# One block for prologue, attention and last stage, with the last stage's first batch woven into the end of attention

**Trace summary.** One profiled execution on the slowest core, in us unless ns is written; L12 is line 12 of the kernel. 1 busy time (PEld: TensorE's weight loads), 2 busy tenths in 40 slices (PEclk: granted clock), 3 DMA queues, 4 the chain that ended last, 5 costly groups with the idle time before them and its releaser, 6 DMA issues. The chain is left out here.

```text
span 1183.0 us, 21540 instructions
## 1 busy us (share of the span) xinstructions
PE 1105.5 (93%) x8000; PEld 997.8 (84%) x8000; DVE 895.3 (76%) x1866; ACT 772.9 (65%) x1387; POOL 486.7 (41%) x591
## 2 busy tenths in 40 slices
PE   4899999999999999999999999999999746999997
PEld 3788888888888888888888888888888745999997
DVE  5577788778877887787778777867787586878885
ACT  4577777777777777777777777777777653444443
POOL 0254456455544554555455545545554500000000
PEclk9999999999999999999999999999999877999999
DMA  4000000010010000000000000000000122243332
GB/s 142 1 1 10 28 10 14 11 32 10 10 27 11 10 9 28 10 10 10 28 9 11 10 28 10 10 11 28 10 10 11 45 71 82 93 139 112 103 117 64
DMA packets 29466, 41.00 MB, mean 35 GB/s; under 512 B 1456, under 2 KB 19120, under 8 KB 29360
## 3 DMA queue, kind: packets, MB, share of 16 engines
q1 hardware_dynamic: 29360, 39.59, 10.2%
HBM read 27.00 MB, written 12.58 MB: 33 GB/s over the span
## 5 line engine op out<-in xcount | busy, mean ns | idle before, releaser
L592 PE MATMUL X<-L_s,T_s 128*128 128x128 f32 (+3 forms) x1920 | 278.5, 303 | 5.7 <-issue 5.7
L592 PEld LDWEIGHTS X<-L_s,T_s 128*128 128x128 f32 x1920 | 266.6, 191 | 16.0 <-issue 5.9
L458 POOL TENSOR_SCALAR prob<-prob,inv 128x512 f32<-128x512 f32 (+1 forms) x248 | 265.7, 1090 | 9.5 <-DVE inv L907 9.5
L517 PE MATMUL X<-xT,W 128*128 128x512 f32 x960 | 236.5, 398 | 6.6 <-PEq L126 6.5
L517 PEld LDWEIGHTS X<-xT,W 128*128 128x128 f32 x960 | 178.0, 190 | 46.3 <-issue 7.1
L729 ACT ACTIVATE gate<-X 128x1024 f32<-128x1024 f32 (+1 forms) x96 | 84.8, 883 | 129.6 <-PE X L592 129.6
L883 DVE SCALAR_TENSOR_TENSOR gate<-gate,X 128x1024 f32<-128x1024 f32 (+1 forms) x96 | 99.5, 1038 | 75.8 <-ACT gate L729 75.8
L737 ACT ACTIVATE prob<-prob,least 128x512 f32<-128x512 f32 (+3 forms) x256 | 141.2, 562 | 6.7 <-DVE least L895 6.7
L448 POOL TENSOR_SCALAR_AFFINE_SELECT T_s<-T_s 128x512 fp32r<-128x512 f32 x128 | 112.5, 901 | 77.4 <-DVE T_s L876 77.4
L876 DVE TENSOR_TENSOR T_s<-X,T_s 128x1024 fp32r<-128x1024 f32 (+1 forms) x96 | 97.5, 1043 | 49.1 <-ACT T_s L715 49.0
L440 POOL TENSOR_SCALAR_AFFINE_SELECT tanh_l<-tanh_l 128x256 f32<-128x256 f32 (+1 forms) x96 | 46.4, 499 | 211.0 <-ACT tanh_l L707 210.8
(11 more groups left out here) (77 smaller groups left out, 1868.2 us busy)
## 6 DMA issues: line engine op xcount, KB each, us to landing
xb<-in_L_attn_x SPq DMA_DIRECT2D x16, 512.0 KB, 4.1
heads_out<-o_s SPq DMA_DIRECT2D x32, 256.0 KB, 2.2
f_o_in<-heads_out SPq DMA_DIRECT2D x8, 1024.0 KB, 5.7
f_xres<-in_L_attn_x SPq DMA_DIRECT2D x8, 512.0 KB, 4.8
out<-f_y SPq DMA_DIRECT2D x8, 512.0 KB, 3.2
w_raw<-in_L_attn_W_qkv SPq DMA_DIRECT2D x6, 512.0 KB, 6.8
tanh_l<-in_L_ffn_w_gate SPq DMA_DIRECT2D x1, 768.0 KB, 4.3
tanh_l<-in_L_ffn_w_up SPq DMA_DIRECT2D x1, 768.0 KB, 4.9
```

The lines of the kernel that those rows point to most:

```text
L458: last = pool.tensor_scalar(v, v, inv[:, h, w - 1:w], None, ALU.mult)
L517: last = pe.matmul(out, sh.W[:, a, k, cols], xT[:, c, k, :], start=(n == 0), stop=(n == 3 * KD - 1))
L592: last = pe.matmul(both[:, h, at:at + (J + 1) * P], T_s[:, h, a, to:to + P], L_s[:, h, c, WIDE[J + 1]:WIDE[J + 1] + (J + 1) * P], start=(J ...
```

**Old kernel.**

| what | value |
|---|---|
| median of three runs | 1185.25 us (1185.08 to 1185.79) |
| the profiled execution's own time | 1184.78 us |
| its span in the trace | 1183.0 us |
| TensorE busy (share of the span) | 1105.5 us (93%) |
| VectorE busy | 895.3 us (76%) |
| ScalarE busy | 772.9 us (65%) |
| GpSimd busy | 486.7 us (41%) |
| mean granted TensorE clock | 0.983 |
| TensorE's first projection | 18.00 us |
| TensorE's first product of the last stage | 988.54 us |

**Task.**

```python
# x: (8, 512, 256) float32; W_qkv (3072, 256), W_out (256, 512) float32
# w_gate, w_up (768, 256), w_down (256, 768) int32
xn = _layernorm(x)
# attention: 8 heads of 64
qu, ku, vu, qc, kc, vc = (xn @ W_qkv.T), split and by head
term1 = where(causal_mask, 0, (qc / 8) @ vu.T)
lookahead = where(causal_mask, 0, sigmoid((qu / 8) @ ku.T))
Su = term1 @ lookahead.T
scores = where(causal_mask, -max, (qc / 8) @ kc.T - silu(Su))
attn_out = (softmax(scores) @ vc) @ W_out.T
# ffn
h = silu(xn @ (w_gate / 127).T) * (xn @ (w_up / 127).T)
out = x + attn_out + h @ (w_down / 127).T
```

**Modification.** The three blocks become one, `layer`. Semaphores take the place of the blocks' ends, and tiles of attention are used again for the prologue's raw weights and for the last stage's tiles. The integer weights and W_out are copied at the start into a tensor in DRAM, in the layout of their places, and are loaded from there in the last pair's step, each straight into its low part's place. ScalarE and VectorE split them within that step; one pass that made floats of the integers is gone. The scan of the three low parts for the flag stands in that step as well. After it TensorE computes the scores of the last pair and the product with the values of the pair before (`drain`), reads the flag, and works through the first batch of the last stage with the rest of the last pair in between (`ffn_first`). The last pair's probabilities are normalised by GpSimd in place of VectorE. The remaining seven batches keep their order.

```diff
-        self.W = sb("W", [P, 2, KD, 6 * INNER], F32R)
+        self.W_plain = sb("W", [P, 2, KD, 6 * INNER], F32)
+        self.W = self.W_plain[:, :, :, :].bitcast(F32R)
...
-def attention(nc, x, w_gate, w_up, w_down, W_out, sh, heads_out):
+def layer(nc, x, W_qkv, w_gate, w_up, w_down, W_out, w_copy, sh, heads_out, out):
...
+        flat_tanh = tanh_l[:, :, :].rearrange("p h c -> p (h c)")
+        flat_gate = gate[:, :, :].rearrange("p h c -> p (h c)")
+        flat_prob = prob[:, :, :].rearrange("p h c -> p (h c)")
+        flat_T = T_s[:, :, :, :].rearrange("p h a c -> p (h a c)")
+        flat_L = L_s[:, :, :, :].rearrange("p h a c -> p (h a c)")
+        W_raw = {t: flat[:, i * 1024:(i + 1) * 1024].rearrange("p (k c) -> p k c", k=KD)
+                 for t, flat, i in ((QU, flat_tanh, 0), (KU, flat_tanh, 1), (VU, flat_gate, 0), (QC, flat_gate, 1),
+                                    (VC, flat_prob, 0), (KC, flat_prob, 1))}
+
+        placed = [v[:, :, :, :].rearrange("p a k c -> p a (k c)") for v in (sh.gate_w, sh.up_w, sh.down_w, sh.out_w)]
+
+        act_s = flat_tanh[:, 0:1024].rearrange("p (n c) -> p n c", n=2)
+        xres = flat_tanh[:, 1024:2048].rearrange("p (n d) -> p n d", n=TT)
+        y_s = flat_prob[:, 0:1024].rearrange("p (n d) -> p n d", n=TT)
+        o_in = flat_gate[:, 0:2048].rearrange("p (n c) -> p n c", n=OT)
+        h_s = [v[:, 0:HT * SEQ].rearrange("p (n c) -> p n c", n=HT) for v in (flat_T, flat_L)]
+        oin_s = [v[:, :, :, :].rearrange("p a b c -> p (a b) c") for v in (qc_s, kc_s)]
...
                 if part == LAST and q == 3:
-                    sp.wait_ge(L_ready, after(LAST_G, 2))
-                    load_weight(0, raw_int.bitcast(I32), w_gate)
-                    load_weight(1, raw_out, W_out)
-                    sp.wait_ge(w_low, 1)
-                    load_weight(2, raw_int.bitcast(I32), w_up)
+                    sp.wait_ge(proj_filled, proj_count(LAST_G, KC))
+                    sp.wait_ge(v_filled, LAST_G + 1)
+                    for n in range(4):
+                        sp.wait_ge(w_copied[n], 16)
+                        sp.dma_start(placed[n][:, LOW, :].bitcast(F32 if n == 3 else I32), w_copy[n]).then_inc(w_loaded[n], 16)
...
+            def copy_weights():
+
+                for n, src in enumerate((w_gate, w_up, w_down, W_out)):
+                    to = w_copy[n].rearrange("p (n d) -> p n d", d=src.shape[1])
+                    sp.dma_start(to, src.rearrange("(n p) d -> p n d", p=P)).then_inc(w_copied[n], 16)
...
+            first_ln.load(sp, x, 0)
+            for t in W_ORDER:
+                sp.dma_start(W_raw[t], W_qkv[:, t * INNER:(t + 1) * INNER].rearrange("(k p) c -> p k c", p=P)) \
+                  .then_inc(W_loaded[t], 16)
+            copy_weights()
+            batches(lambda b, part: run_steps(b, part, step))
+            sp.wait_ge(xT_low, BATCH * KD)
+            ffn_ln.load(sp, x, 1)
+            sp.wait_ge(L_ready, after(LAST_G, 2))
+            load_xres(0)
+            sp.wait_ge(low_max_taken, 3)
+            sp.dma_start(low_row[:, :], low_max[:, :]).then_inc(low_max_gathered, 16)
+            sp.wait_ge(scores_emptied, after(LAST_G, 2))
+            load_o(0)
             store_o(LAST_G - 1, 0)
-            sp.wait_ge(w_low, 3)
-            load_weight(3, raw_int.bitcast(I32), w_down)
-            sp.wait_ge(low_max_taken, 3)
-            sp.dma_start(low_row, low_max[:, :]).then_inc(low_max_gathered, 16)
             store_o(LAST_G, 1)
-            sp.wait_ge(o_stored[0], 16 * BATCH * PAIRS // 2)
-            sp.wait_ge(o_stored[1], 16 * BATCH * PAIRS // 2)
+            batches(ffn)
+            store_y(BATCH - 1)
+            sp.wait_ge(y_stored, 16 * BATCH)
...
             mask_silu(LAST_G, 2)
+            for j in range(3):
+                norm(LAST_G, j)
+            batches(ffn)
...
+            def turn_first_x():
+                pe.wait_ge(ident_ready, 1)
+                pe.wait_ge(first_ln.done, 1)
                 for k in range(KD):
                     for n in range(TT):
-                        last = pe.transpose(XT[k][:, n * P:(n + 1) * P], xb[:, n, k * P:(k + 1) * P], sh.ident[:, :])
-                    last.then_inc(xT_filled, 1)
+                        last = pe.transpose(double[0][:, k, n * P:(n + 1) * P], xb[:, n, k * P:(k + 1) * P], ident[:, :])
+                    last.then_inc(x_turned, 1)
+
+            def first_project(t):
+                pe.wait_ge(W_split, W_ORDER.index(t) + 1)
+                project_into(bank("proj", t)[:, :], t, 0)
+
+            def first_values():
+                pe.wait_ge(W_split, W_ORDER.index(VC) + 1)
+                values_into(bank("V", 0), 0, 0)
...
+            def drain():
+
+                g = LAST_G + 1
+                pe.wait_ge(PT_low, after(LAST_G - 1, 1))
+                pe.wait_ge(silu_done, after(LAST_G, 0))
+                scores(LAST, BATCH, 0, g, 0, double[2])
+                pe.wait_ge(PT_low, after(LAST_G - 1, 0))
+                scores(LAST, BATCH, 0, g, 1, double[0])
+                pe.wait_ge(silu_done, after(LAST_G, 2))
+                scores(LAST, BATCH, 0, g, 2, double[1])
+                pe.wait_ge(PT_low, after(LAST_G - 1, 2))
+                attend(LAST, BATCH, 0, g, double[3])
+
+            def ffn_first(products):
+
+                g = LAST_G + 1
+                pe.wait_ge(w_low, 2)
+                for m in range(5):
+                    gate_up(0, m, products)
+                pe.wait_ge(scores_emptied, after(LAST_G, 0))
+                turn_probs(LAST, BATCH, g, 0, double[2])
+                pe.wait_ge(o_copied, 2 * LAST_G)
+                turn_probs(LAST, BATCH, g, 1, double[3][:, 0, :])
+                gate_up(0, 5, products)
+                pe.wait_ge(hidden_done, 5)
+                turn_probs(LAST, BATCH, g, 2, double[0])
+                pe.wait_ge(w_low, 4)
+                down(0, 0, products)
+                down(0, 1, products)
+                attend(LAST, BATCH, 1, g + 1, double[3])
+                project_o(0, 0)
+                down(0, 2, products)
+                ffn_x(1)
+                project_o(0, 1)
+                project_o(0, 2)
+                down(0, 3, products)
+                project_o(0, 3)
...
+            turn_first_x()
+            pe.wait_ge(x_split, KD)
+            first_project(QU)
+            first_project(KU)
+            first_project(VU)
+            first_values()
+            first_project(QC)
+            first_project(KC)
+            batches(lambda b, part: run_steps(b, part, step))
+            drain()
...
+            def high_weights(n):
+                act.wait_ge(w_loaded[n], 16)
+                raw = placed[n][:, LOW, :].bitcast(F32 if n == 3 else I32)
+                act.activation(placed[n][:, HIGH, :], raw, ACT.Copy).then_inc(w_high, 1)
...
+            def ffn_first():
+                exp_of(LAST_G, 0)
+                copy_o_low(LAST_G - 1, double[3])
+                exp_of(LAST_G, 1)
+                tanh_of(0, 0)
+                exp_of(LAST_G, 2)
+                tanh_of(0, 1)
+                high_h(0, 0)
+                tanh_of(0, 2)
+                high_h(0, 1)
+                tanh_of(0, 3)
+                high_h(0, 2)
+                tanh_of(0, 4)
+                high_h(0, 3)
+                high_PT(LAST_G, 0, double[2])
+                high_PT(LAST_G, 1, double[3][:, 0, :])
+                tanh_of(0, 5)
+                high_PT(LAST_G, 2, double[0])
+                high_h(0, 4)
+                high_o(0, 0)
+                high_h(0, 5)
+                high_o(0, 1)
+                copy_o_low(LAST_G, double[3])
+                high_o(0, 2)
+                high_o(0, 3)
+                high_ffn_x(1)
...
+                tanh_of_L(g, 1)
+                tanh_of_L(g, 2)
+                high_L(g, 1)
+                if part == LAST and q == 3:
+                    high_weights(0)
+                if ahead:
+                    high_proj(g + 1, QU, par)
+                high_T(g, 2)
+                if back1:
+                    exp_of(g - 1, 0)
+                if part == LAST and q == 3:
+                    high_weights(1)
+                if ahead:
+                    high_proj(g + 1, KU, par)
+                if back1:
+                    exp_of(g - 1, 1)
+                high_L(g, 2)
+                if part == LAST and q == 3:
+                    high_weights(2)
+                if ahead:
+                    high_proj(g + 1, VU, par)
+                if q == 2:
+                    high_xT(part, b)
+                if part == LAST and q == 3:
+                    high_weights(3)
...
+            def take_low_max(n):
+
+                dve.wait_ge(w_low, n + 1)
+                dve.tensor_reduce(low_max[:, n:n + 1], placed[n][:, LOW, :].bitcast(F32), mybir.AxisListType.X, ALU.max,
+                                  apply_absolute_value=True).then_inc(low_max_taken, 1)
+
+            def take_has_low():
+
```

(209 more changed lines are left out.)

577 lines of the change are left out of this document (214 added, 363 removed).

**Forecast.** TensorE was taken to bound both long stages, with idle time at two seams. From 1185.25 us, 13 us at the attention to last stage seam and 5 us at the start gave 1167 us; eight times in ten 1159 to 1176.

**Effect.** The edit saved 1.7% of the run time.

| | before | after |
|---|---|---|
| median | 1185.16 us (1184.44 to 1185.79, 4 runs) | 1164.81 us (1163.48 to 1166.38, 4 runs) |
| ratio after to before | | 0.9829, 95% interval 0.9812 to 0.9846 |
| span of the profiled execution | 1183.0 us | 1161.8 us |
| TensorE busy | 1105.5 us | 1102.6 us |
| mean granted TensorE clock | 0.983 | 0.991 |

The change is faster by 20.35 us (1.7%). TensorE does the same 8000 products; its busy time fell by 2.9 us, so nearly all of the 21.2 us between the two profiled spans is idle time that is gone.

What follows compares the result with a forecast made beforehand.

Steps and rivals of the forecast that it cites:

- The main cause: The change acts on the two seams where TensorE, which bounds both long stages, stands idle.
- The start: At the first projection: without the block's end projections start near 13, the first pair's product about 5 us sooner.
- The last stage's start: At the hand-over from attention: the last stage should start near 967, 21.5 us sooner than 988.54.
- the scores: In the last pair's drain: scores start near 958 to 959 instead of 953.8.
- What the first batch gives back: Last stage's first batch: last pair's turned probabilities and attend add about 5 us of TensorE, VectorE waits 3 to 4.
- this seam: Hand-over from attention to the last stage: net gain about 13 us.
- the two conversions of weights ahead of the last split of L: On VectorE in the last pair's step: 1.74 us per pass, so the sums start about 3.5 us later.
- The three scans: Ahead of the last two splits of turned probabilities, which the first drain product needs: 5.2 us.
- The rival, that the one block disturbs the steps: New tile placing loses 0.65 us in each of 32 steps (21 us), ending near 1188 us; chance of slower 0.05.

**Why the prediction was right.**

The forecast was 1167 us, 18 us less; measured were 1164.81 us, 20.4 us less. Sums are the products of the tables L and T, turned probabilities the softmax output transposed on TensorE, scores and attend the products with the keys and with the values; the weave is the last pair's remaining work done in between products of the last stage's first batch. Point by point:

- **The main cause.** What the change removes is idle time of TensorE at two seams between the kernel's blocks: products now run there. At the seam from attention to the last stage, TensorE's idle time from the last turned probabilities of the step to the second batch fell from 25.9 to 10.3 us, and its busy time from 37.8 to 34.8 us. Taking the change apart on the chip gives: putting back the one wait at the start costs 5.8 us, taking out the weave 8.7 us, and splitting the weights late in that unwoven kernel another 6.2 us; together 20.7 us, where the whole change measures 20.4 us. With weave and early split both out the kernel is still 5.5 us faster than before, as the start's 5.8 us would have it.
- **The start, forecast at 5 us.** It was 5.07 us in the trace (24.87 instead of 29.94 for the first pair's first product) and 5.8 us as the price of the wait alone. The reading was right: the projections need the split x and the first piece of W_qkv, not the end of a block.
- **The last stage's start, forecast 21.5 us sooner apart from the start's gain.** It was 27.17 us sooner, less 5.07 us of the start: 22.1 us. On the way there the scores too came where they were forecast, at 958.65 with the start's gain added back (forecast 958 to 959), and the flag was there in time: TensorE stood 0.45 us ahead of the first gate product.
- **What the first batch gives back, forecast at 8 to 9 us.** It was 7.2 us: the first batch took 31.13 us instead of 23.92. Its busy time grew by 4.1 us (forecast 5) and its idle time from 0.5 to 3.65 us (forecast 3 to 4 us more); the granted clock there was 1.00 against 0.94 before. So this seam gave 14.9 us where 13 were forecast. Of the 21.2 us between the profiled spans another 1.2 us lie in the seven later batches and are no effect of the change.
- **The step that missed in part: the two conversions of weights ahead of the last split of L, forecast to put 3.5 us on the path through the sums.** The size was right and the path incomplete. The sums came 3.74 us later within the step (19.07 us after its first product instead of 15.33). But with all conversions moved behind that split the sums came 3.8 us sooner and the kernel took 1164.76 us, the same. A second path of nearly the same length ran beside the sums: GpSimd normalises the pair before, and its eight passes took 12.98 us instead of 8.52 beside VectorE's conversions. In the change they ended at 943.03 and the first sums at 943.67; with the conversions moved they took 13.07 us, and the turned probabilities waited for them until 943.15. The prediction looked at the wait of the sums alone; that its time still came out there is luck, as the second path could as well have been the longer one. With conversions and scans out of the step altogether (the unwoven kernel that splits late) the scores started 29.5 us after the step's first product, in the change 37.5 us: the 8.0 us are near the 3.5 + 5.2 us of the forecast. No run took GpSimd alone off the pair before, so the share of each path is not shown.
- **The three scans, forecast at 5.2 us.** They took 5.06 us and stood where it was said: 6.18 us of idle time ahead of the scores. Their price at the end was smaller than their length: with conversions and scans moved the kernel took 1162.12 us, 2.6 us less than with the conversions alone moved.
- **GpSimd as the last pair's normaliser was not in the sum.** Unwoven it costs 3.6 us (1169.02 us with VectorE, 1173.61 us with GpSimd, beside kernels before of 1184.35 and 1185.30 us); the ratios give 3.0 us and the profiles 4.0 us. Woven, no product waited for it: the turned probabilities came among the gate products without a wait for GpSimd. That is why the weave looks worth 8.7 us against one unwoven kernel and 5.1 us against the better one. The woven kernel with VectorE as normaliser was not run.
- **The rival, that the one block disturbs the steps,** did not occur: from the first pair's product to the last pair's the kernel took 891.18 us, before 890.88.

TensorE's clock had a part: before, its granted clock was 0.69 of full speed from the last turned probabilities to the last stage, a mean over its two levels of 1.2 and 2.4 GHz, after two to ten microseconds of idle time ahead of each group; after, it was 1.00 in the woven batch. The 20 turned blocks of the last pair took 3.97 us before and 2.56 us (1.47 + 1.09) after. The page "TensorE: Matmul & The Clock Gate" of the Trainium skill, section "What's actually happening", says that the slow clock is the default state and that activity releases the engine from it. The trace agrees: 0.69 in the stretch with the gaps, 1.00 in the woven batch. The whole effect at the seam is 3.0 us of busy time, so it follows from the idle time and is not the main cause.

What stays open: what the copy of the weights in DRAM is worth by itself was not tried. The late splits in one block, with early loads and GpSimd as normaliser, were 5.5 us faster than before (3.4 to 7.5), no more than the start's 5.8 us; so the early load, the pass saved and the block's end bring at most about what GpSimd's slower normalising (3.6 us) takes.

**What to carry to other kernels.**

At the seam of two stages, list which operand each first product really needs: here the first projection needed the split x and one of six weight pieces, and the gate products needed nothing of attention's last pair, only weights, a flag and free banks. Work that is moved early into a full step must be priced on every engine that meets it, GpSimd's queue too, and not only at the next wait of TensorE. And a slow engine need not cost anything where independent products run meanwhile; here it cost 3 to 4 us as soon as they were gone.

**What the hardware showed that was not expected.**

GpSimd slows down beside VectorE's passes over two operands in SBUF: a scaling of 128x512 took 1.56 us before and 3.77 us beside two weight conversions of 128x1536 (3.72 us together); with all four conversions in a row, the eight passes together took 13.07 us, against 8.52 before and 8.51 where the conversions came later than the passes. ScalarE is not the cause: its own conversions ended at 934.74, and the pass of 128x384 from 935.34 still took 3.52 us instead of 1.25, beside VectorE's alone. The page "SBUF — State Buffer" of the Trainium skill, section "SBUF: two separate sides", says that a VectorE operation with two SBUF inputs and a GpSimd operation that reads SBUF share one port pair, which whichever starts first holds for its whole instruction while the other is blocked. The trace agrees that one gives way to the other and that GpSimd lost most: 4.5 us over 6.6 us of conversions, while the first conversion took 2.05 us instead of 1.76. Who started first cannot be read off so exactly: that conversion and GpSimd's pass of 930.05 to 931.59 overlap in the profile.

The granted clock of the same first steps differed between executions: from 25 to 35 us it was 0.86 in the unwoven kernel's profile and 1.00 in that of the unwoven kernel with VectorE as normaliser, and the first sums started at 41.87 and 38.95 us with the same work ahead of them. These 2.9 us are as much as some of the terms above, so between such profiles only the lengths of stretches compare, not times from their start. The seven later batches took 170.5 us in the profiles of before, of the unwoven kernel, of the two with moved conversions and of the one with the wait at the start put back, 170.1 us with the weights split late, and 169.3 us in those of after and of the unwoven kernel with VectorE. Kernels with the same program for these batches stand on both sides; so 1.24 us of the difference between the two spans is no effect of the change.
